# Attention and mixture of experts: the maximum products as pairs of 64-deep products on the two halves of TensorE's rows

### What is the reference?

```python
qkv = jnp.einsum('bnd,ed->bne', layernorm(x), w_qkv)     # x: (2, 2048, 128), w_qkv: (192, 128)
q, k, v = jnp.split(qkv, 3, axis=-1)                     # 64 features each
sim = jnp.einsum('bid,bjd->bij', q, k) * 64 ** -0.5
attn = softmax(where(causal, sim, -max), axis=-1)
x = x + jnp.einsum('bnd,od->bno', attn @ v, w_out) + b_out
xf = layernorm(x).reshape(4096, 128)
top_w, top_idx = lax.top_k(xf @ gate_w, 2)               # 8 experts
h = gelu(xf @ w1[e] + b1[e])                             # 512 hidden, for each chosen expert e
x = x + sum over the chosen e of softmax(top_w)[e] * (h @ w2[e] + b2[e])
```

### Which lines change?

The maximum pass takes two query tiles at a time. The even tile is multiplied on rows 0 to 63 with the high part of the keys in k_hl; the odd one on rows 64 to 127 with the same keys in k_h1, whose copy now lies there. Both are issued when the odd item's bank is free. The low part of the keys (rows 64 to 127 of k_hl) no longer enters the maximum. The low part of the queries and k_h1 move to rows 64 up, the row of the maxima goes to row 0, and rows 1 to 63 are zeros, so the second score product is 128 deep. VectorE fills more at the start, the key's low part waits for both of ScalarE's copies, and mneg has 2 columns in place of 66. The schedule places the two items of a pair together.

```diff
@@ -45,7 +45,7 @@
     LAST = MAXT - (ROUNDS - 1) * UN
     FAR = 1 << 20
 
-    N_FILLS, N_CONSTS, N_WEIGHTS = 18, 10, 5
+    N_FILLS, N_CONSTS, N_WEIGHTS = 19, 10, 5
     XR, HR, WR = 4, 4, 4
     HALVES = 2
     FH = FC // HALVES
@@ -85,10 +85,10 @@
     timed += [(FIRST_STEP[NG] + n, 0, ("AE", NG - 1, n)) for n in range(LAG)]
     start, xt_at = FIRST_STEP[NG], {}
     for G in reversed(range(NG)):
-        parts = [("MX", (t, c)) for t in range(GT) for c in range(G % GB + 1)]
+        parts = [("MX", (t + i, c)) for t in range(0, GT, 2) for c in range(G % GB + 1) for i in range(2)]
         last = min(start, FIRST_STEP[G] - AS_GAP - MR_GAP)
         timed.append((last + MR_GAP, 1, ("MR", G, 0)))
-        gaps = [0, XT_GAP + PACE, PACE, PACE, PACE + MX_GAP] + [PACE] * (len(parts) - 1)
+        gaps = [0, XT_GAP + PACE, PACE, PACE, 2 * PACE + MX_GAP] + [0, 2 * PACE] * (len(parts) // 2 - 1) + [0]
         parts = [("XT", 0), ("QP", 0), ("KP", 0), ("VP", 0)] + parts
         start = max(last - sum(gaps) - PACE, -2.0 if G == 0 else EARLIEST)
         squeeze = (last - start) / (sum(gaps) + PACE)
@@ -185,12 +185,12 @@
         xn = xn2[:, :, :].rearrange("p r (t d) -> p r t d", t=GT)
         xT = sb("xT", [D, 2, GQ])
         q_hi = sb("q_hi", [P, QR, GQ], f32r)
-        q_lo = sb("q_lo", [DH + 1, QR, GQ], f32r)
+        q_lo = sb("q_lo", [P, QR, GQ], f32r)
         k_hl = sb("k_hl", [P, KR * GQ], f32r)
-        k_h1 = sb("k_h1", [DH + 1, KR * GQ], f32r)
+        k_h1 = sb("k_h1", [P, KR * GQ], f32r)
         V = sb("V", [P, VR * GT, DH + 1])
         mpart = sb("mpart", [P, GT, GB])
-        mneg = sb("mneg", [P, GT, DH + 2], f32r)
+        mneg = sb("mneg", [P, GT, 2], f32r)
         prob = sb("prob", [P, PR, GQ])
         spare = sb("spare", [P, GQ])
         oB = sb("oB", [DH + 1, GQ])
@@ -256,7 +256,6 @@
         vec = sem("vec")
         var_ready, rstd_ready = sem("var_ready"), sem("rstd_ready")
         xn_ready = sem("xn_ready")
-        k_hi_ready = sem("k_hi_ready")
         mneg_ready = sem("mneg_ready")
         bank_full, bank_act, bank_dve = sem("bank_full"), sem("bank_act"), sem("bank_dve")
         scores_ready, probs_ready, pv_done = sem("scores_ready"), sem("probs_ready"), sem("pv_done")
@@ -487,8 +486,8 @@
 
                     if G >= KR:
                         act.wait_ge(scores_ready, FIRST_STEP[GB])
-                    a.activation(k_hl[:, keys_of(G)], ps[:, :], copy).then_inc(k_hi_ready, 1)
-                    a.activation(k_h1[0:DH, keys_of(G)], ps[0:DH, :], copy).then_inc(bank_act, 1)
+                    a.activation(k_hl[:, keys_of(G)], ps[:, :], copy)
+                    a.activation(k_h1[DH:P, keys_of(G)], ps[DH:P, :], copy).then_inc(bank_act, 1)
                 elif stage == "VP":
                     if G >= VR:
                         act.wait_ge(pv_done, FIRST_STEP[GB])
@@ -497,7 +496,9 @@
                 elif stage == "MR":
                     if G >= QR:
                         act.wait_ge(scores_ready, FIRST_STEP[G - QR + 1])
-                    a.activation(q_lo[DH:DH + 1, G % QR, :], ps[DH:DH + 1, :], copy).then_inc(bank_act, 1)
+                    if G == 0:
+                        act.wait_ge(consts0, N_FILLS)
+                    a.activation(q_lo[0:1, G % QR, :], ps[0:1, :], copy).then_inc(bank_act, 1)
                 elif stage == "AS":
                     s = FIRST_STEP[G] + n
                     act.wait_ge(scores_ready, s + 1)
@@ -566,7 +567,11 @@
                 dve.wait_ge(vec, links[0])
 
             v.memset(wo_aug[DH:DH + 1, D:D + 1], 1.0).then_inc(consts0, 1)
-            v.memset(k_h1[DH:DH + 1, :].bitcast(f32), 1.0).then_inc(consts0, 1)
+            v.memset(k_h1[0:DH, :].bitcast(f32), 0.0).then_inc(vec, 1)
+            v.memset(q_lo[0:DH, :, :].bitcast(f32), 0.0).then_inc(consts0, 1)
+            links[0] += 1
+            dve.wait_ge(vec, links[0])
+            v.memset(k_h1[0:1, :].bitcast(f32), 1.0).then_inc(consts0, 1)
 
             def layernorm_stats(G, stats_of, mv_of, veps_of, ready):
                 for t in range(GT):
@@ -610,10 +615,10 @@
                     dve.wait_ge(bank_act, ACT_READS[item(stage, G) - 1])
                     if G >= QR:
                         dve.wait_ge(scores_ready, FIRST_STEP[G - QR + 1])
-                    v.tensor_tensor(q_lo[0:DH, G % QR], ps[0:DH, :], q_hi[0:DH, G % QR].bitcast(f32),
+                    v.tensor_tensor(q_lo[DH:P, G % QR], ps[DH:P, :], q_hi[DH:P, G % QR].bitcast(f32),
                                     ALU.subtract).then_inc(bank_dve, 1)
                 elif stage == "KP":
-                    dve.wait_ge(k_hi_ready, G + 1)
+                    dve.wait_ge(bank_act, ACT_READS[item(stage, G) - 1])
                     v.tensor_tensor(k_hl[DH:P, keys_of(G)], ps[DH:P, :], k_hl[DH:P, keys_of(G)].bitcast(f32),
                                     ALU.subtract).then_inc(bank_dve, 1)
                 elif stage == "MX":
@@ -632,7 +637,7 @@
                         dve.wait_ge(bank_full, item("MR", G - 1))
                     else:
                         dve.wait_ge(consts0, N_FILLS)
-                    v.tensor_reduce(mneg[:, :, DH], mpart[:, :, 0:g + 1], AX.X, ALU.max,
+                    v.tensor_reduce(mneg[:, :, 0], mpart[:, :, 0:g + 1], AX.X, ALU.max,
                                     negate=True).then_inc(mneg_ready, 1)
                 elif stage == "OP":
 
@@ -860,20 +865,28 @@
                 elif stage == "MX":
 
                     t, c = n
-                    width = GQ if c < g else (t + 1) * P
                     k0 = keys_of(b * GB + c).start
                     if n == (0, 0):
                         pe.wait_ge(bank_act, ACT_READS[item("QP", G) - 1])
                         pe.wait_ge(bank_dve, DVE_READS[item("KP", G) - 1])
-                    ins = t_.matmul(ps[:, 0:width], q_hi[:, G % QR, t * P:(t + 1) * P], k_hl[:, k0:k0 + width],
-                                    start=True, stop=(c < g))
-                    if c == g:
-                        ins = t_.matmul(ps[:, width - P:width], ident_b[:, :], mask_qk[:, :], start=False, stop=True)
-                    ins.then_inc(bank_full, 1)
+                    if t % 2:
+                        upper = ps
+                        for lo, o, tile in ((0, lower_bank, t - 1), (DH, upper, t)):
+                            width = GQ if c < g else (tile + 1) * P
+                            ins = t_.matmul(o[:, 0:width], q_hi[lo:lo + DH, G % QR, tile * P:(tile + 1) * P],
+                                            (k_h1 if lo else k_hl)[lo:lo + DH, k0:k0 + width], start=True, stop=(c < g))
+                            if c < g:
+                                ins.then_inc(bank_full, 1)
+                        if c == g:
+                            for o, tile in ((lower_bank, t - 1), (upper, t)):
+                                t_.matmul(o[:, tile * P:(tile + 1) * P], ident_b[:, :], mask_qk[:, :], start=False,
+                                          stop=True).then_inc(bank_full, 1)
+                    else:
+                        lower_bank = ps
                 elif stage == "MR":
                     pe.wait_ge(mneg_ready, G + 1)
                     for t in range(GT):
-                        ins = t_.matmul(ps[0:DH + 1, t * P:(t + 1) * P], mneg[:, t, 0:DH + 1], ident_r[:, :],
+                        ins = t_.matmul(ps[0:2, t * P:(t + 1) * P], mneg[:, t, :], ident_r[:, :],
                                         start=True, stop=True)
                     ins.then_inc(bank_full, 1)
                 elif stage == "AS":
```

### What does the profiler show before the change?

The page is one execution under the profiler, slowest core; times in us unless marked ns, Lnnn a source line. Parts: engine busy times, 40 slices in busy tenths (PEclk is TensorE's granted clock), DMA queues, the critical chain, the costliest instruction groups (busy, mean ns, idle before and its releaser), DMA issues.

```text
span 411.0 us, 9665 instructions
## 1 busy us (share of the span) xinstructions
PE 331.4 (81%) x2109; PEld 248.5 (60%) x2110; DVE 246.6 (60%) x1032; ACT 164.2 (40%) x452; POOL 155.6 (38%) x181
## 2 busy tenths in 40 slices
PE   2868899798888999999230899999999999999900
PEld 1445465455445465655120799888888888888800
DVE  6666758757439668644653365555555555555663
ACT  2344262344434444443110465445454444545400
POOL 5100005473161034447655054434434343544520
PEclk9999999899999999999655699999999999999965
DMA  4980000000010001001013232221222222126339
GB/s 117 317 258 2 0 2 27 28 27 27 2 52 0 2 20 34 26 28 45 32 39 94 59 85 63 59 57 54 59 58 56 58 54 55 56 58 174 85 108 301
DMA packets 39027, 27.52 MB, mean 67 GB/s; under 512 B 4703, under 2 KB 35778, under 8 KB 38994
## 3 DMA queue, kind: packets, MB, share of 16 engines
q1 hardware_dynamic: 29298, 16.03, 14.1%
q0 software_dynamic: 4320, 8.47, 6.3%
q10 hardware_dynamic: 5376, 2.63, 2.2%
HBM read 15.95 MB, written 11.61 MB: 67 GB/s over the span
## 4 chain that ended last, share of the span: by engine, by line
PE 47%; DVE 17%; issue 12%; DVEq 9%; POOL 5%; DMA 4%; ACT 3%; SPq 1%; POOLq 0%; ACTq 0%
PE pv L837 10%; PE st L953 7%; PE pv L964 6%; DVEq L769 4%; PE wk L853 4%; PE wk L868 3%; POOL dispatched_rows L444 3%; PE st L891 3%; DVE y_ring L777 3%; DVE w_st L771 3%; DVEq L775 3%; PE st L892 3%; PE wk L918 2%; PE wk L953 2%; DMA xn<-expert_results 2%
## 5 line engine op out<-in xcount | busy, mean ns | idle before, releaser
L454 POOL DMA_INDIRECT expert_results<-y_ring,goes_to x71 | 72.3, 1018 | 99.1 <-DVE y_ring L780 95.4
L540 ACT ACTIVATE hT<-st,b1T 128x128 f32<-128x128 f32 x214 | 62.9, 367 | 76.2 <-PE st L953 76.2
L444 POOL DMA_INDIRECT dispatched_rows<-rows,slot x64 | 62.6, 978 | 80.3 <-DVE slot L721 63.9
L964 PE MATMUL pv<-w_sb,hT 128*128 x568 | 79.7, 283 | 0.5 <-ACT hT L540 0.2
L837 PE MATMUL pv<-prob,V 128*65 128x512 f32 (+3 forms) x160 | 72.4, 536 | 0.0
L964 PEld LDWEIGHTS pv<-w_sb,hT 128*128 128x128 f32 x568 | 68.9, 191 | 4.9 <-issue 1.7
L507 ACT ACTIVATE prob<-st 128x512 f32<-128x512 f32 (+1 forms) x80 | 42.6, 532 | 69.2 <-PE st L892 41.1
L953 PE MATMUL st<-xgT,w_st 128*128 128x128 f32 x428 | 66.1, 292 | 5.0 <-DVE w_st L771 2.4
L953 PEld LDWEIGHTS st<-xgT,w_st 128*128 128x128 f32 x428 | 54.3, 195 | 14.1 <-DVE w_st L771 12.1
L626 DVE TENSOR_REDUCE mpart<-wk 128x1 f32<-128x512 f32 (+2 forms) x80 | 45.8, 605 | 13.3 <-PE wk L871 7.3
L771 DVE COPY w_st<-w_sb 128x512 f32 x71 | 30.6, 431 | 35.2 <-issue 18.1
(11 more groups left out here) (148 smaller groups left out, 418.8 us busy)
## 6 DMA issues: line engine op xcount, KB each, us to landing
rows<-dispatched_rows SPq DMA_DIRECT2D x71, 65.0 KB, 1.8
w_sb<-in_L_ffn_w_dram SPq DMA_DIRECT2D x16, 256.0 KB, 6.2
xs_<-in_L_attn_x_dram SPq DMA_DIRECT2D x8, 256.0 KB, 5.0
out_dram<-xs_ ACTq DMA_DIRECT2D x8, 256.0 KB, 5.3
expert_results<-y_ring,goes_to POOLq DMA_INDIRECT x71, 2.3
dispatched_rows<-rows,slot POOLq DMA_INDIRECT x64, 2.3
xn<-expert_results SPq DMA_DIRECT2D x4, 256.0 KB, 4.9
rows<-expert_results SPq DMA_DIRECT2D x4, 256.0 KB, 5.1
```

The costliest lines, as they stand in the source:

```text
L444: g.indirect_dma_start(out=disp, out_offset=bass.IndirectOffsetOnAxis(ap=slot[:, r, k, n:n + 1], axis=0), in_=rows[:, r, n, k, :], in_offs ...
L454: g.indirect_dma_start(out=ys, out_offset=bass.IndirectOffsetOnAxis(ap=goes_to[:, u:u + 1], axis=0), in_=y[:, u, :], in_offset=None, bound ...
L540: ins = a.activation(hT[:, k % HR, c * P:(c + 1) * P], h_ps[k % 2][half][:, i * P:(i + 1) * P], ACT.Gelu, bias=b1T[:, bass.ds(e * FC + c, 1)])
L964: ins = t_.matmul(pv[k % 2][:, 0:D], hT[:, k % HR, c * P:(c + 1) * P], w2_sb[:, bass.ds(e, 1), c].rearrange("p a d -> p (a d)"), start=(c ...
```

### How fast was the old version?

| | us |
|---|---|
| median of 3 runs | 413.7 (412.9 to 416.7) |
| the profiled execution's own time | 412.77 |
| its span in the profile | 411.0 |
| TensorE busy | 331.4 (81%) |
| VectorE busy | 246.6 (60%) |
| ScalarE busy | 164.2 (40%) |
| GpSimd busy | 155.6 (38%) |

### What was expected?

TensorE's product stream was taken to set the pace through attention. 413.7 + 3.9 (late start) - 7.7 (pairs) + 1.5 (longer waits) + 2 (gain kept by the maximum wait) = 413.4 us, 80% range 407.5 to 419.5.

### What happened to the run time?

Run time went up by 5.7%.

| | us |
|---|---|
| median after | 437.6 (436.7 to 438.4, 4 runs) |
| median before, in the same comparison | 413.3 |
| ratio after to before | 1.057, 95% interval 1.051 to 1.063 |
| the profiled execution after, its own time | 438.44 |
| its span in the profile | 436.7 |

What follows compares the result with a forecast made beforehand.

Steps and rivals of the forecast that it cites:

- Each full pair saves 0.24 us, 7.7 us in all: Attention's maximum products on TensorE: halves stream at once, 24 full pairs save 5.8 us and 16 diagonal pairs 1.9 us.
- One to two us for longer waits: TensorE's waits: keys' low part awaits ScalarE's second copy, pairs leave two reductions holding two of three banks; adds 1 to 2 us.
- The late start costs 3.9 us: Kernel start: three VectorE fills in a row delay normalization and identity by 3.9 us, all expected at the end.
- 128 rows in place of 65 cost nothing: Second score product on TensorE: deepening from 65 to 128 rows adds no time, as both depths already take equal time.
- The wait for the negated maximum keeps 2 us of the gain: TensorE's wait for the negated maximum, 10.5 us before, was to keep about 2 us of the pairs' saving.
- The other side at 419 us: Rival: no overlap or reductions set the pace, leaving late start and longer waits, about 419 us; slower by over 1%: 0.28.

### Why was the prediction wrong?

The forecast was 413.4 us, no change; the kernel took 437.6 us. The main cause is two things in the pairs, which the forecast counted as a gain of 7.7 us. Going between 128-deep and 64-deep products costs TensorE more than the halves save: 0.63 us for a pair against 0.46 us for two full products, 4 to 7.5 us over the kernel. And the order that issues two products together lets TensorE's clock fall: taken back at full depth, it gave 6 us in the medians, and 12 us by the end of the maxima in the profiled executions. The late start adds about 5 us.

- **"Each full pair saves 0.24 us, 7.7 us in all": wrong, the step that failed.** That the halves stream at once is right: both products of a pair start at the same time, and a pair holds the chain of waits 0.43 us where a single 64-deep product holds 0.42. But the next 128-deep product takes 0.44 us in place of 0.24, so a pair costs 0.63 us where two 128-deep products take 0.46. A full pair loses 0.17 us, and 40 at that price are 6.8 us (an estimate; a narrower pair at the diagonal has less to save and loses more). With both products of each pair made 128 deep (and the late start undone in both kernels) the median fell from 432.4 to 424.9 us, and the maxima of the last group were done 4.2 us earlier in the profiles. With the kernel before changed only to 64-deep products, one at a time, it rose from 415.0 us to between 442.2 and 455.2 us. A single one standing alone cost 0.61 us like a whole pair, though a part of this rise is a low clock (0.56 from 20 to 50 us). The Trainium skill, TensorEngine Tiling (Array Packing), section Key Properties, says that a change of the tiling mode drains TensorE. By that rule the trace agrees: the product that comes after the change begins only about 0.2 us after the 64-deep stream's own 0.23 us is through, and is itself slower by 0.2 us, its weight load starting with it (129.96 us both) and not 0.23 us ahead of it as before. The Trainium skill, TensorE: Matmul & The Clock Gate, section Why this matters for your kernels, has products on distinct row groups run at the same time, with starts at most 4 ns apart. Here both rows of a pair read 129.53 us, which agrees as far as rows of 0.01 us can tell.
- **"One to two us for longer waits": the mechanism was there, the size and the effect were not.** A pair needs two of three banks, so TensorE waits for VectorE's reductions 6.8 us in place of 2.2. Some of them lie at the start of the maximum pass, behind a first wait of 1.6 us for the keys' low part (0.7 us before), and there the clock falls. With the start undone and products 128 deep, the pair order left TensorE busy 3.01 us of the stretch from 15 to 20 us at a granted clock of 0.76, where the kernel before was busy 3.48 us at 1.00; from 20 to 50 us it had 0.58, and the kernel after 0.59, in place of 1.00. With the order of single products put back the time fell from 424.9 to 419.0 us and the clock rose to 0.94. With the pair order kept and products that nothing reads added to hold the clock at 1.00 it fell to 419.7 us, though work was added. In the profiles that gave back 7.5 of the 12.2 us of the pair order. The forecast did not consider the clock, and so put at nothing what it costs.
- **"The late start costs 3.9 us": right in kind, 1 us short.** The identity began 4.9 us later, since the gaps between the three fills (0.3 and 0.6 us) came on top of their lengths. The same fills alone in the kernel before cost 1.1%, some 5 us (419.1 against 415.0 us in the medians); undone in the kernel after they gave back 5.2 us.
- **"128 rows in place of 65 cost nothing": right.** The second score product holds 0.23 to 0.24 us in both kernels.
- **"The wait for the negated maximum keeps 2 us of the gain": it did not apply.** It stayed at 10 us (10.0 against 10.5), and there was no gain to keep.
- **The other side at 419 us, "the halves do not overlap, or the reductions become the pace", was the wrong rival.** The halves overlap and still lose, and the waits for reductions, 6.8 us in all, are far from the 24 us. The rival that was missing is what a passage between depths costs.

These parts are shown, their shares of the 24 us only roughly. The steps were taken one on top of the other. The start undone gave 5.2 us in the medians, 128-deep products 7.5, the single order 6.0, and 3 to 4 us are left; the maxima of the last group, 23.8 us late in the profile after, came 4.6, 4.2 and 12.2 us earlier, and 2.9 are left. In another order the shares would differ, for the low clock has more than one way in: with the start undone it stayed low at either depth as long as the order of the pairs did (0.58 from 20 to 50 us), and single 64-deep products brought it about in the order of the kernel before (0.56), with TensorE busy 4.21 us of the stretch from 15 to 20. Why that kernel's clock falls stays open. Nor does the mean granted clock of a whole execution tell the loss: one run of the kernel after had 0.932, as the profiled one of the kernel before, and took 436.9 us.

### What carries over to other kernels?

Two products on the halves of TensorE's rows, strewn one pair at a time between 128-deep products, cost 0.63 us here against 0.46 us for the two full ones. Only a row of pairs with nothing between them could gain: an estimate from the 0.23 us that a second 64-deep product adds right behind the first gives 0.86 us for two pairs against 0.92, and no run here shows it. Before pairing items in a ring of three banks, look at what the engine waits for in the first microseconds of the stage, and read the granted clock there. A fill at the start is priced by its elements in one partition (3072 took 2.62 us on 1 row and on 64 rows, 1536 took 1.34 us) and by who waits for it: one fill of ones on all 64 rows, with zeros on the other operand from an idle engine, does the work of three fills in a row.

### What did the runs show of the hardware?

- A 64-deep product between 128-deep ones costs 0.4 us over its stream of 0.23 us, in two parts of about 0.2 us, before the next product and in it (chain of waits: 0.42 us, then 0.43 in place of 0.24); a second 64-deep product right behind the first costs 0.23 us, and one beside it on the other half nothing.
- Added TensorE work made a kernel 5.2 us faster (424.9 to 419.7 us; 427.1 to 419.9 us in the profiled executions) by keeping the granted clock at 1.00 in place of 0.58 from 20 to 50 us. The Trainium skill, TensorE: Matmul & The Clock Gate, section What's actually happening, says that the throttled level is the default and activity releases it; by that rule the runs agree.
- At the very start the clock row reads 1.00 while products are slow: the kernel before takes 2.05 us for two projection products at 10.6 us and 1.10 us for the same two at 28.05 us. Lengths of known products tell the level there, the row does not.
